# Attention and forward layer on one core: norms joined on GpSimd, the forward product in two pieces, x and q produced earlier, and the value products moved inside steps that hold a piece

## The chip, the cores and the metric

The kernel runs on one core of one Trainium2 chip. The metric is the device time of one execution in microseconds (us). TensorE (PE) multiplies matrices into PSUM, VectorE (DVE) reduces and takes statistics, ScalarE (ACT) does the exponentials and copies out of PSUM, GpSimd (POOL) does elementwise work in SBUF, and SyncE (SP) issues nearly all DMAs.

## What is computed

```python
# x: (8, 1024, 256) float32; 16 heads of 16, 4 groups of keys and values
def attn(x):
    q, k, v = x @ Wq, x @ Wk, x @ Wv          # k, v: 64 columns, each head group shared by 4 heads
    q, k = rope(q), rope(k)
    p = softmax(q @ k.T / sqrt(256))          # per head, 1024 x 1024
    return (p @ v).reshape(B, S, D) @ Wo
def ffn(x):
    return x @ (ternary(weight) * alpha).T + bias
x = x + layernorm(attn(layernorm(x)))
x = x + layernorm(ffn(layernorm(x)))
```

## The kernel before, in words

The eight rows of the batch are cut into halves of 512 queries: `Half(b, qc)`, 16 in all, worked off one after the other by `schedule`. A half has 32 **steps** (4 groups of keys and values, 8 tiles of 128 keys). Every engine walks through the same steps in an order written out by hand, and waits on semaphores for the others. In the text the halves are numbered 0 to 15; odd ones have `qc` 1.

In each step PE issues four **pairs**. A pair is one matmul into `smax` (L858, `maxima`: scores with queries on the partitions, 12 steps ahead, only to find each query's largest score) and one into `ring` (L902: scores with keys on the partitions). The two use different rows of the array and run side by side. VectorE takes two `row_max` reductions in a step (L1080, `reduce_max`), the first after the second pair, the second after the fourth; there are two buffers in `smax`, so the first pair of the next step waits for the first reduction of this one, and its third pair for the second. ScalarE takes the exponential of each `ring` tile (L765) in order. `ring` has three slots (`RING = 3`, `ring_free`): a matmul group that writes item n of the ring waits until ScalarE has read item n - 3. PE also issues the **values** of two steps ago (L880, `values`, probabilities times v into `pv`).

Everything else is done in **pieces** of the projections around the attention: parts of `XT` (x transposed), `Q`, `K`, `V` for a later half, and `WO` (output product), `HT` (transposes for the forward layer) and `FF` (forward product) for the half before. The tables `PRO`, `PRO1` and `EPI` say in which step a piece stands. A piece comes behind the second pair, writes one slot of the ring, and ScalarE copies it out. So the items of a step with a piece are pair 0, pair 1, piece, pair 2, pair 3, that is five. In a step without a piece the values are issued in two parts, behind the second and the fourth pair; in a step with one all at once behind the fourth (`values_at`).

Norms: VectorE takes the statistics of 4 tiles (8 for x) in `moments` (L1064), joins them there (L1068 to L1071), GpSimd takes the root (`root`, L368) and normalises (`normalise`, L375), and adds the residual (L454, L473). `A_MOM`, `Y_MOM`, `F_MOM`, `X_MOM` say in which steps the statistics of the attention output, of the sum behind it, of the forward output and of the next x are taken; `A_NORM`, `Y_NORM`, `F_NORM`, `X_NORM` where GpSimd follows. SP issues the loads of x and of the residual at the start of a half, and the store of the half before in step 31, where it waits for the forward norm.

Behind the last attention half stands a half without scores (`h.alone`), in which VectorE does what GpSimd does elsewhere, and nothing overlaps.

Of the kernel before, what the change touches and what calls it, by code (L numbers as in the profile page):

```python
# [80 lines left out]
       4: [("Q", 0, 0, 0)], 6: [("Q", 0, 0, 1)], 7: [("Q", 0, 1, 0)], 12: [("Q", 0, 1, 1)],  # L81
# [18 lines left out]
X_NORM_FIRST, X_NORM, A_NORM, Y_NORM, ACT_SPLIT, BIAS, F_NORM = 9, 15, 13, 17, 21, 26, 31  # L100
K_ROT, Q_ROT, Q1_ROT = 18, 22, 22
# [12 lines left out]
class Half:  # L114


    def __init__(self, b, qc, scores=True, maxima=STEPS, turned=range(1, HKV + 1), pro=None, pro1=None,
                 epi=None, base=0, first=0, steps=STEPS, load_x=None, mom=None, flush=True,
# [38 lines left out]
    def jobs(self, s):  # L157
# [5 lines left out]
        if self.epi is not None:  # L163
            out += EPI.get(s, [])
# [1041 lines left out]
```

## Time and profile before

| | |
|---|---|
| three runs | 1598.99, 1601.89 (median), 1608.09 us |
| the profiled execution | 1599.84 us, of which the span of its instructions is 1598.0 us |
| PE busy | 1465.5 us (92%) |
| VectorE busy | 1389.0 us (87%) |
| ScalarE busy | 1245.5 us (78%) |
| GpSimd busy | 594.1 us (37%) |
| chain that ended last | PE 51%, VectorE 36% |

Busy times are sums over the span. The chain is followed back from the last instruction, at each step to what released it, so its shares say whose work the time consisted of.

### The profile page before, as it was taken

The numbers are of one execution on the slowest core, as the hardware profiler recorded it, in microseconds if no ns is written. First come the engines' busy times: TensorE is split into PE (matmuls) and PEld (weight loads), VectorE is DVE, ScalarE is ACT, GpSimd is POOL, SyncE is SP. The second block draws the span as 40 slices with busy tenths as digits, with TensorE's granted clock in tenths as the row PEclk, the third lists the DMA queues.
The fourth block names the chain that finished last, engine by engine and source line by source line (L and its number), as shares of the span: only waits on it lengthen the run. The fifth ranks groups of instructions, "written<-read, shape, count | busy, mean of one in ns | idle before, by whom it ended". The sixth has DMA issues, their size and how long they took to land.

```text
span 1598.0 us, 30856 instructions
## 1 busy us (share of the span) xinstructions
PE 1465.5 (92%) x11746; PEld 461.9 (29%) x11746; DVE 1389.0 (87%) x1893; ACT 1245.5 (78%) x2484; POOL 594.1 (37%) x646
## 2 busy tenths in 40 slices
PE   6789999999999999999999999999999999999882
PEld 5122322323232332323222232322323232222221
DVE  5889898999989899899989999898888999999814
ACT  2178888888888788888888888887788888888771
POOL 4214053352615345161533525162451613422220
PEclk9589999999999999999999999999999999999996
DMA  3311302113030211214020220212112130201010
GB/s 117 98 24 33 99 20 72 31 56 81 23 86 26 89 39 50 54 32 113 22 79 22 68 71 27 80 28 91 35 37 67 32 87 17 85 16 41 16 41 20
DMA packets 72867, 84.83 MB, mean 53 GB/s; under 512 B 17584, under 2 KB 58416, under 8 KB 71280
## 3 DMA queue, kind: packets, MB, share of 16 engines
q1 hardware_dynamic: 71904, 82.08, 18.1%
q8 instruction: 93, 1.52, 0.4%
q10 hardware_dynamic: 816, 0.79, 0.1%
q14 instruction: 54, 0.44, 0.1%
HBM read 46.66 MB, written 24.64 MB: 45 GB/s over the span
## 4 chain that ended last, share of the span: by engine, by line
PE 51%; DVE 36%; DMA 4%; issue 3%; ACT 3%; POOL 2%; SPq 0%; POOLq 0%; ACTq 0%; DVEq 0%
DVE row_max L1080 27%; PE smax L858 18%; PE pv L880 16%; PE ring L976 4%; PE ring L902 3%; PE ring L949 3%; ACT probs L765 3%; DMA inv_rows<-inv_sums_dram 2%; PE ring L964 2%; DVE sy_bn L1064 1%; PE ring L926 1%; PE ring L982 1%; DVE sf_bn L1064 1%; DMA inv_sums_dram<-inv_sums 1%; PE ring L941 1%
## 5 line engine op out<-in xcount | busy, mean ns | idle before, releaser
L1080 DVE TENSOR_REDUCE row_max<-smax 128x1 f32<-128x1024 f32 x1024 | 1202.6, 1215 | 129.5 <-PE smax L858 126.6
L765 ACT ACTIVATE probs<-ring 128x512 f32<-128x512 f32 x2048 | 1106.3, 598 | 218.3 <-PE ring L902 209.6
L858 PE MATMUL smax<-k_rows,q_rows 48*128 48x512 f16 x2048 | 633.0, 390 | 69.3 <-DVE row_max L1080 61.7
L902 PE MATMUL ring<-q_rows,k_rows 50*128 50x512 f16 x2048 | 650.3, 385 | 5.5 <-DMA q_rows<-max_rows 3.2
L880 PE MATMUL pv<-probs,v_cols 128*32 128x256 f32 (+1 forms) x6000 | 601.7, 473 | 1.4 <-ACT heads L817 1.0
L858 PEld LDWEIGHTS smax<-k_rows,q_rows 48*128 48x128 f16 x2048 | 121.1, 94 | 580.6 <-DVE row_max L1080 307.9
L880 PEld LDWEIGHTS pv<-probs,v_cols 128*32 128x32 f32 x6000 | 118.7, 108 | 280.6 <-issue 160.6
L902 PEld LDWEIGHTS ring<-q_rows,k_rows 50*128 50x128 f16 x2048 | 134.7, 93 | 80.2 <-ACT probs L765 71.0
L483 POOL TENSOR_TENSOR attnT<-pairs,inv_rows 128x512 f32<-128x512 f32 x31 | 39.5, 1276 | 259.2 <-DMA inv_rows<-inv_sums_dram 259.2
L368 POOL TENSOR_TENSOR sa_rs<-sa_ve,m_half 128x4 f32<-128x4 f32 x16 | 16.3, 1018 | 243.4 <-DVE sa_ve L1071 243.4
L976 PE MATMUL ring<-wo_sb,attnT 128*128 128x256 f32 x256 | 74.1, 416 | 15.0 <-DVE attnT L483 10.5
L949 PE MATMUL ring<-xT,wq_sb 128*128 128x256 f32 x256 | 71.9, 407 | 5.1 <-ACT rot_in L750 5.1
L461 POOL TENSOR_TENSOR act_parts<-actT,act_parts 128x512 f16<-128x512 f32 x30 | 34.1, 1158 | 105.1 <-DVE act_parts L1143 105.1
L368 POOL TENSOR_TENSOR sf_rs<-sf_ve,m_half 128x4 f32<-128x4 f32 x16 | 16.3, 1016 | 132.2 <-DVE sf_ve L1071 132.2
L976 PEld LDWEIGHTS ring<-wo_sb,attnT 128*128 128x128 f32 x256 | 45.5, 197 | 45.7 <-issue 33.0
L949 PEld LDWEIGHTS ring<-xT,wq_sb 128*128 128x128 f32 x256 | 44.3, 191 | 32.1 <-issue 17.8
L467 POOL TENSOR_TENSOR act<-act,bias_sb 128x256 f32<-128x256 f32 x60 | 42.2, 735 | 23.6 <-ACT act L807 19.2
L750 ACT ACTIVATE rot_in<-ring 128x256 f32<-128x256 f32 x80 | 30.5, 383 | 21.4 <-DVE q_parts L447 6.7
L817 ACT ACTIVATE heads<-pv 128x512 f32<-128x512 f32 x64 | 38.4, 600 | 8.2 <-PE pv L880 8.0
L750 ACT ACTIVATE act<-ring 128x256 f32<-128x256 f32 x64 | 24.5, 383 | 25.7 <-PE ring L976 21.5
L982 PE MATMUL ring<-wfT,act_parts 128*128 128x256 f16 x256 | 40.2, 284 | 2.8 <-DVE act_parts L461 2.8
L1064 DVE BATCH_NORM_STATS2 sf_bn<-act 128x6 f32<-128x256 f32 x64 | 23.4, 408 | 18.5 <-POOL act L467 18.5
(126 smaller groups left out, 972.4 us busy)
## 6 DMA issues: line engine op xcount, KB each, us to landing
q_stage_dram<-q_parts SPq DMA_DIRECT2D x45, 256.0 KB, 2.5
q_rows<-q_stage_dram SPq DMA_DIRECT2D x30, 384.0 KB, 5.6
x_in<-in_L_attn_x SPq DMA_DIRECT2D x8, 1024.0 KB, 6.7
pairs<-heads SPq DMA_DIRECT2D x64, 128.0 KB
inv_rows<-inv_sums_dram SPq DMA_DIRECT2D x32, 256.0 KB
res<-in_L_attn_x SPq DMA_DIRECT2D x16, 512.0 KB, 4.4
out<-res SPq DMA_DIRECT2D x16, 512.0 KB, 3.0
k_rows<-k_stage_dram SPq DMA_DIRECT2D x64, 96.0 KB, 3.9
```

Of the source, the lines that this page charges most:

```text
L467: eng.tensor_tensor(act[:, t, :], act[:, t, :], bias_sb[:, :], ALU.add).then_inc(biased, 1)
L483: eng.tensor_tensor(attnT[:, pair % DT, :], pairs[:, pair % DT, :], inv_rows[:, pair % DT, :], ALU.mult)\
L750: eng.activation(dst, src, ACT.Copy).then_inc(ring_read, 1)
L765: eng.activation(probs[:, s % PSLOTS, j, :], ring[:, n % RING, :], ACT.Exp, scale=score_unit).then_inc(ring_read, 1)
L858: mm = eng.matmul(smax[:, side, c, :], q_rows[at:to, qc, kv * KVP + jp, qt * P:(qt + 1) * P], k_rows[at:to, kv, c * 512:(c + 1) * 512], st ...
L880: mm = eng.matmul(pv[j * VCOLS:(j + 1) * VCOLS, cols], v_cols[:, g, kt, :], probs[:, s % PSLOTS, j, cols], start=(kt == 0 and first == 0), ...
L902: eng.matmul(ring[:, n % RING, :], k_rows[at:to, g, kt * P:(kt + 1) * P], q_rows[at:to, h.qc, g * KVP + j // 2, :], start=True, stop=True)\
L949: mm = eng.matmul(dst[:, 0:HALF // 2], wq_sb[:, dt, a[1], :, :, :].rearrange("p i r h -> p (i r h)"), xT[:, dt, at:at + HALF // 2], start= ...
L976: mm = eng.matmul(dst[:, 0:D], attnT[:, dt, a[0] * P:(a[0] + 1) * P], wo_sb[:, dt, :], start=(dt == 0), stop=(dt == DT - 1))
L982: mm = eng.matmul(dst[:, 0:D], act_parts[:, m, dt, a[0] * P:(a[0] + 1) * P], wfT[:, dt, :], start=(k == 0), stop=(k == 2 * DT - 1))
L1064: eng.bn_stats(bn[:, i, :], src[:, i, :]).then_inc(mom, 1)
L1080: eng.tensor_reduce(row_max[:, g % 2, at:at + 1], smax[:, side, :, :].rearrange("p c n -> p (c n)"), AX.X, ALU.max).then_inc(max_read, 1)
```

## The change

`moments` keeps only the statistics. A new function `join` does on GpSimd what VectorE did behind them, in eight small operations ahead of the root; in the last half `join_here` keeps it on VectorE. The forward product has two pieces of two tiles (steps 25 and 27) in place of four of one. `HT` moves from steps 19 and 20 to 20 and 22, and the split into float16 parts follows each of them. All `Q` pieces move to steps 4 to 7, and the rotation of q on GpSimd from step 22 to step 8. The statistics of x move from steps 8 to 14 to steps 0 to 7. SP stores in step 3 of the next half, loads the residual in step 6, and loads x in step 5 of an even half, ahead of the `max_rows` transfers. Residual sums are added tile by tile. In the half at the end PE gets matmuls without use (`warm`), and the result is stored in four parts. And in a step with a piece the values are issued behind the third pair instead of the fourth.

```diff
-PRO = {... 4: [("Q", 0, 0, 0)], 6: [("Q", 0, 0, 1)], 7: [("Q", 0, 1, 0)], 12: [("Q", 0, 1, 1)],
+PRO = {... 4: [("Q", 0, 0, 0)], 5: [("Q", 0, 0, 1)], 6: [("Q", 0, 1, 0)], 7: [("Q", 0, 1, 1)],
...
-        12: [("Q", 1, 0, 0)], 14: [("Q", 1, 0, 1)], 15: [("Q", 1, 1, 0)], 16: [("Q", 1, 1, 1)]}
+        4: [("Q", 1, 0, 0)], 5: [("Q", 1, 0, 1)], 6: [("Q", 1, 1, 0)], 7: [("Q", 1, 1, 1)]}
...
-       19: [("HT", 0)], 20: [("HT", 1)],
-       24: [("FF", 0)], 25: [("FF", 1)], 26: [("FF", 2)], 27: [("FF", 3)]}
+       20: [("HT", 0)], 22: [("HT", 1)], 25: [("FF", 0, 2)], 27: [("FF", 2, 2)]}
...
-X_MOM_FIRST, X_MOM = (0, 1, 2, 5, 6, 7, 8, 8), (8, 9, 10, 11, 12, 12, 14, 14)
-A_MOM, Y_MOM, F_MOM = (9, 10, 11, 12), (15, 15, 16, 16), (29, 29, 30, 30)
+X_MOM_FIRST, X_MOM = (0, 1, 2, 5, 6, 7, 8, 8), (0, 1, 2, 3, 4, 5, 6, 7)
+A_MOM, Y_MOM, F_MOM = (9, 10, 11, 12), (15, 15, 16, 16), (27, 27, 29, 30)
...
-X_NORM_FIRST, X_NORM, A_NORM, Y_NORM, ACT_SPLIT, BIAS, F_NORM = 9, 15, 13, 17, 21, 26, 31
-K_ROT, Q_ROT, Q1_ROT = 18, 22, 22
+X_NORM_FIRST, X_NORM, A_NORM, Y_NORM, F_NORM = 9, 18, 13, 17, 31
+ACT_SPLIT, BIAS = {21: 0, 23: 1}, {26: (0, 1), 28: (2, 3)}
+X_LOAD_FIRST, X_LOAD, STORE, RES_LOAD = 13, 5, 3, 6
+K_ROT, Q_ROT_FIRST, Q_ROT, Q1_ROT = 18, 22, 8, 8
...
     def values_at(self, s):
 
-        return {3: ALL} if self.jobs_behind(s, 1) else {1: (0, 1), 3: (1, 2)}
+        return {2: ALL} if self.jobs_behind(s, 1) else {1: (0, 1), 3: (1, 2)}
...
+        def join(eng, st, n, mom, nth):
+
+            bn, mv, nm, ve, _, joined = st
+            at = nth * JOIN_OPS
+            eng.wait_ge(mom, (nth + 1) * n)
+            eng.tensor_tensor(mv[:, :, 0], bn[:, :, 1], bn[:, :, 4], ALU.add).then_inc(joined, 1)
+            eng.tensor_tensor(mv[:, :, 1], bn[:, :, 1], bn[:, :, 4], ALU.subtract).then_inc(joined, 1)
+            eng.tensor_tensor(ve[:, :], bn[:, :, 2], bn[:, :, 5], ALU.add).then_inc(joined, 1)
+            eng.wait_ge(joined, at + 3)
...
-            eng.tensor_tensor(res[:, :, :], res[:, :, :], act[:, :, :], ALU.add).then_inc(a_norm, 1)
...
+            for t in range(ST):
+                eng.wait_ge(a_norm, RAISED + nth * (ST + 1) + 2 + t)
+                eng.tensor_tensor(res[:, t, :], res[:, t, :], act[:, t, :], ALU.add).then_inc(y_added, 1)
...
+                    if h.late is not None and s == STORE:
+                        lb, lq = h.late
+                        eng.wait_ge(f_norm, RAISED + (lb * 2 + lq + 1) * (ST + 2))
+                        eng.dma_start(out[lb, lq * HALF:(lq + 1) * HALF, :].rearrange("(t p) d -> p t d", p=P),
+                                      res[:, :, :]).then_inc(stored, 16)
+                    if h.epi is not None and s == RES_LOAD:
+                        load_res(*h.epi)
+                    if h.load_x is not None and h.pro is not None and s == h.x_load:
+
+                        eng.wait_ge(ring_full, h.done("XT", 1, 1))
+                        load_x(h.load_x)
...
+                        for t in range(a[1]):
+                            for k in range(2 * DT):
+                                m, dt = k // DT, k % DT
+                                at = (a[0] + t) * P
+                                mm = eng.matmul(dst[:, t * D:(t + 1) * D], act_parts[:, m, dt, at:at + P],
+                                                wfT[:, dt, :], start=(k == 0), stop=(k == 2 * DT - 1))
...
+WARM_AT = {2: 44, 12: 38, 22: 16}
```

PE's order around a `WO` piece, before: the values (`pv`) stand behind both pairs of `smax` and `ring` matmuls, and the next step's two pairs and its piece follow.

```order
L976 MATMUL ring<-wo_sb,attnT 128x256 [waits divided,ring_read]
L976 MATMUL ring<-wo_sb,attnT 128x256
L858 MATMUL smax<-k_rows,q_rows 128x512 [waits max_read]
L902 MATMUL ring<-q_rows,k_rows 128x512 [waits ring_read]
L858 MATMUL smax<-k_rows,q_rows 128x512
L902 MATMUL ring<-q_rows,k_rows 128x512 [waits ring_read]
L880 MATMUL pv<-probs,v_cols 32x512 [waits ring_read]
L880 MATMUL pv<-probs,v_cols 32x512 x3
L858 MATMUL smax<-k_rows,q_rows 128x512 [waits max_read]
L902 MATMUL ring<-q_rows,k_rows 128x512 [waits ring_read]
```

The same place of the changed kernel, up to the next `WO` piece (L1053 is L976 of before, L933 is L858, L979 is L902, L955 is L880).

```order
L1053 MATMUL ring<-wo_sb,attnT 128x256
L933 MATMUL smax<-k_rows,q_rows 128x512 [waits max_read]
L979 MATMUL ring<-q_rows,k_rows 128x512 [waits ring_read]
L955 MATMUL pv<-probs,v_cols 32x512 [waits ring_read]
L955 MATMUL pv<-probs,v_cols 32x512 x3
L933 MATMUL smax<-k_rows,q_rows 128x512
L979 MATMUL ring<-q_rows,k_rows 128x512 [waits ring_read]
L933 MATMUL smax<-k_rows,q_rows 128x512 [waits max_read]
L979 MATMUL ring<-q_rows,k_rows 128x512 [waits ring_read]
L933 MATMUL smax<-k_rows,q_rows 128x512
L979 MATMUL ring<-q_rows,k_rows 128x512 [waits ring_read]
L1053 MATMUL ring<-wo_sb,attnT 128x256 [waits divided,ring_read]
```

Between the values and the next piece there were two pairs; now there are three, and the piece still waits (`ring_read`) for the exponential of the first of them.

GpSimd's order between the last statistics of the attention output and the residual sum, before and, in the second fence, in the changed kernel (`sa_` are that norm's statistics).

```order
L368 TENSOR_TENSOR sa_rs<-sa_ve,m_half 128x4 [waits a_mom]
L375 TENSOR_SCALAR act<-act,sa_nm,sa_rs 128x256 [waits a_norm]
L375 TENSOR_SCALAR act<-act,sa_nm,sa_rs 128x256 x3
L454 TENSOR_TENSOR res<-res,act 128x1024 [waits a_norm,res_loaded]
```

```order
L405 TENSOR_TENSOR sa_mv<-sa_bn 128x4 [waits a_mom]
L406 TENSOR_TENSOR sa_mv<-sa_bn 128x4
L407 TENSOR_TENSOR sa_ve<-sa_bn 128x4
L409 TENSOR_SCALAR sa_nm<-sa_mv 128x4 [waits sa_joined]
L410 TENSOR_SCALAR sa_ve<-sa_ve 128x4
L411 TENSOR_SCALAR sa_mv<-sa_mv 128x4
L413 TENSOR_TENSOR sa_mv<-sa_mv 128x4 [waits sa_joined]
L415 TENSOR_TENSOR sa_ve<-sa_ve,sa_mv 128x4 [waits sa_joined]
L398 TENSOR_TENSOR sa_rs<-sa_ve,m_half 128x4 [waits sa_joined]
L423 TENSOR_SCALAR act<-act,sa_nm,sa_rs 128x256 [waits a_norm]
```

Eight operations now stand on GpSimd between VectorE's last statistics and the root, where there were none.

## Rows read from the trace of the kernel before

**Rows 1.** The page: busy time, share of the span and instructions of each engine.
```profile
PE 1465.5 (92%) x11746; PEld 461.9 (29%) x11746; DVE 1389.0 (87%) x1893; ACT 1245.5 (78%) x2484; POOL 594.1 (37%) x646
```

**Rows 2.** Windows of halves 7, 8 and 11: length, busy time, clock.
```profile
core 0: us, PE busy (x) PEld busy (x) DVE busy (x) ACT busy (x) POOL busy (x), PEclk, DMA share, GB/s
724.90:816.98 92.08, 87.79 (x718) 28.16 (x716) 85.81 (x124) 76.98 (x154) 39.07 (x46) 1.00 0.21 60
816.98:909.95 92.97, 88.96 (x718) 26.85 (x716) 84.54 (x106) 78.12 (x157) 38.19 (x40) 1.00 0.18 51
1094.83:1193.49 98.66, 92.81 (x718) 29.21 (x716) 85.96 (x124) 76.95 (x154) 39.06 (x46) 0.95 0.20 56
```

**Rows 3.** Timeline: an `HT` piece with the pair behind it; four reductions.
```profile
501.60 0.66 PE L970 MATMUL ring<-ident,act 128*128 128x128 f32 x4
...
502.19 0.39 PE L858 MATMUL smax<-k_rows,q_rows 48*128 48x512 f16 x1
...
505.42 4.60 DVE L1080 TENSOR_REDUCE row_max<-smax 128x1 f32<-128x1024 f32 x4
```

**Rows 4.** Timeline of a `WO` step of half 7: start, duration, idle before and its releaser.
```profile
755.77 0.39 PE L902 MATMUL ring<-q_rows,k_rows 50*128 50x512 f16 x1
...
756.26 1.08 ACT L765 ACTIVATE probs<-ring 128x512 f32<-128x512 f32 x2 [0.52 <-PE ring L902]
...
756.30 1.13 PE L976 MATMUL ring<-wo_sb,attnT 128*128 128x256 f32 x4
...
757.37 0.39 PE L902 MATMUL ring<-q_rows,k_rows 50*128 50x512 f16 x1
...
757.60 0.38 PE L902 MATMUL ring<-q_rows,k_rows 50*128 50x512 f16 x1
...
757.90 1.07 PE L880 MATMUL pv<-probs,v_cols 128*32 128x512 f32 x8
758.90 0.09 PEld L858 LDWEIGHTS smax<-k_rows,q_rows 48*128 48x128 f16 x1 [0.84 <-issue]
```

**Rows 5.** Timeline of an `XT` step: an exponential, and the pair that waits for it.
```profile
826.46 0.59 ACT L765 ACTIVATE probs<-ring 128x512 f32<-128x512 f32 x1
...
827.10 0.09 PEld L902 LDWEIGHTS ring<-q_rows,k_rows 50*128 50x128 f16 x1 [0.39 <-ACT probs L765]
```

**Rows 6.** Timeline of half 7: the weight loads of a `V` piece.
```profile
728.05 0.97 PEld L964 LDWEIGHTS ring<-wv_sb,xT 128*128 128x128 f32 x8 [0.42 <-issue]
```

**Rows 7.** Timeline: a fourth pair, and the reduction that waits for it.
```profile
830.25 0.38 PE L858 MATMUL smax<-k_rows,q_rows 48*128 48x512 f16 x1
...
830.66 1.22 DVE L1080 TENSOR_REDUCE row_max<-smax 128x1 f32<-128x1024 f32 x1 [0.30 <-PE smax L858]
```

**Rows 8.** Timeline: VectorE joins a norm, then a reduction, then the pair behind it.
```profile
763.59 0.38 DVE L1068 BATCH_NORM_AGGREGATE sa_mv<-sa_bn 128x2 f32<-128x6 f32 x4
...
764.15 2.35 DVE L1080 TENSOR_REDUCE row_max<-smax 128x1 f32<-128x1024 f32 x2
...
765.42 0.39 PE L858 MATMUL smax<-k_rows,q_rows 48*128 48x512 f16 x1 [1.07 <-DVE row_max L1080]
```

**Rows 9.** The page: the group of VectorE's statistics of the forward output, busy, mean ns.
```profile
L1064 DVE BATCH_NORM_STATS2 sf_bn<-act 128x6 f32<-128x256 f32 x64 | 23.4, 408 | 18.5 <-POOL act L467 18.5
```

**Rows 10.** Groups of GpSimd's instructions: busy us, mean ns.
```profile
L467 POOL TENSOR_TENSOR act<-act,bias_sb 128x256 f32<-128x256 f32 x60 | 42.2, 735 | 23.6 <-ACT act L807 19.2 <-PE ring L902 4.4
...
L375 POOL TENSOR_SCALAR act<-act,sa_nm,sa_rs 128x256 f32<-128x256 f32 x60 | 32.4, 554 | 1.6
...
L368 POOL TENSOR_TENSOR sa_rs<-sa_ve,m_half 128x4 f32<-128x4 f32 x16 | 16.3, 1018 | 243.4 <-DVE sa_ve L1071 243.4
...
L693 POOL MEMSET m_half<- 128x8 f32 x1 | 0.1, 105 | 0.0
```

**Rows 11.** Windows: everything behind the last attention half.
```profile
1553.60:1598.00 44.40, 10.77 (x40) 7.84 (x40) 17.71 (x53) 5.22 (x11) 3.03 (x3) 0.65 0.11 33
```

**Rows 12.** The page: DMA issues, KB each, us to landing.
```profile
x_in<-in_L_attn_x SPq DMA_DIRECT2D x8, 1024.0 KB, 6.7
```

More of the change, by code:

```diff
@@ L109, with turn_of, rot_at, split_at @@
 SPLIT_ALL = sum(SPLIT_OPS)
+def turn_of(row, what):
+    return (("K", "Q0", "Q1") if row <= 1 else ("Q0", "K", "Q1")).index(what)
+def rot_at(row, what):
+    return row * ROT_ALL + sum(6 if w else 3 for w in ((0, 1, 1) if row <= 1 else (1, 0, 1))[:turn_of(row, what)])
+def split_at(row, what):
+    return row * SPLIT_ALL + 2 * turn_of(row, what)
+JOIN_OPS = 8
 SPLIT_ACT = DT
@@ L129, in __init__ @@
         self.steps = range(first, steps)
+        self.late = late
         self.load_x = load_x
-        self.mom = mom if mom is not None else load_x if scores else None
+        self.mom = mom
         self.early = pro is not None and mom is not None
@@ L441, in split_q @@
             src, hi, lo = rot_out[:, :, :], q_parts[:, 0, :, a, :], q_parts[:, 1, :, a, :]
[L442 to L443 removed]
+            before = split_at(row, Q_HALF[a])
+            eng.wait_ge(rot_step, rot_at(row, Q_HALF[a]) + ROT_OPS[1 + a])
             at_least(eng, q_staged[a], row * 16 * NBLK)
@@ L488, in roots @@
             if h.mom is not None and s == h.x_norm:
-                root(eng, st_x, KT, x_mom, x_norm, h.mom)
+                join(eng, st_x, KT, x_mom, h.mom)
+                root(eng, st_x, KT, x_norm)
             if h.epi is not None:
@@ L494, in roots @@
                     if s == at:
-                        root(eng, st, ST, mom, norm, nth)
+                        if h.alone:
+                            eng.wait_ge(mom, (nth + 2) * ST + 2)
+                        else:
+                            join(eng, st, ST, mom, nth)
+                        root(eng, st, ST, norm)
         def between(eng, h, s):
@@ L543, in stage_q @@
             def stage_q(b, qc):
-                before = b * SPLIT_ALL + sum(SPLIT_OPS[:1 + qc])
+                before = split_at(b, Q_HALF[qc])
                 at_least(eng, q_loaded[qc], b * 16 * 2)
@@ L663, in half @@
                         stage_k(h.pro)
-                    if h.epi is not None and s == STEPS - 1:
+                    if h.epi is not None and s == STEPS - 1 and h.alone:
                         eb, eq = h.epi
-                        eng.wait_ge(f_norm, RAISED + (eb * 2 + eq + 1) * (ST + 2))
-                        eng.dma_start(out[bass.ds(eb, 1), eq * HALF:(eq + 1) * HALF, :]
-                                      .rearrange("a (t p) d -> p (a t) d", p=P), res[:, :, :])\
-                           .then_inc(stored, 16)
+                        for t in range(ST):
+                            at = eq * HALF + t * P
+                            eng.wait_ge(last_added, t + 1)
+                            eng.dma_start(out[eb, at:at + P, :], res[:, t, :]).then_inc(stored, 16)
                 if h.alone and h.pro is not None:
@@ L711, in half @@
                         take_v(h, h.b + 1, g)
-                    if h.alone and h.pro is not None and s == Q_ROT:
+                    if h.alone and h.pro is not None and s == Q_ROT_FIRST:
                         rotate_first_q(eng, h, 1, ALU.add, rot_other)
@@ L823, in _, with warm @@
             eng.wait_ge(consts, CONSTS)
-            for _ in range(WARM):
-                eng.matmul(smax[:, 0, 0, 0:P], ident[:, :], ident[:, :], start=True, stop=True)
+            def warm(n):
+                for _ in range(n):
+                    eng.matmul(smax[:, 0, 0, 0:P], ident[:, :], ident[:, :], start=True, stop=True)
+            warm(WARM)
             eng.wait_ge(squared, 2)
@@ L891, in half @@
                     parts = h.values_at(s) if (h.scores and s >= LAG) or (h.flush and s < LAG) else {}
+                    if h.alone and h.epi is not None and s in WARM_AT:
+                        warm(WARM_AT[s])
                     for i, j in enumerate(JORDER):
```

192 lines of the change are left out of this document (108 added, 84 removed).

## Prediction

> **What bounds the kernel now.** The page comes first: PE 92% busy, VectorE 87%, ScalarE 78% [rows 1]. No engine stands out, so the question is who waits for whom inside a step, and for that I read windows of single halves, then the timeline. Half 7 took 92.08 us with VectorE busy 85.81, half 8 took 92.97 with 84.54 [rows 2]. In a step without a piece nothing but VectorE counts: four reductions in a row take 4.60, one alone 1.22, so they follow each other every (4.60 - 1.22) / 3 = 1.13 us, a step is 2.26, and the next step's first pair starts 1.27 after the start of the reduction that it waits for [rows 3, 7, 8]. 32 such steps would be 72.3; a half takes 20 more.
>
> A step with a piece is PE's. In the `WO` step the pairs start 0.23 apart, the piece 0.53 after the first pair, takes 1.06, the values start 0.30 behind the fourth pair and take 1.00, and the step is 758.90 - 755.77 = 3.13 long [rows 4]. An `HT` or `XT` piece is 0.59 [rows 3], a `V` piece at least the 0.97 of its weight loads, taken as 1.04 [rows 6]. Two latencies link the engines. An exponential starts 756.26 - 755.77 = 0.49 after its pair [rows 4], and PE may write into the slot 827.10 - 826.46 = 0.64 after the exponential started [rows 5]. So a pair's slot is read, and PE released, 1.13 after the pair started. And a reduction starts 0.41 to 0.48 after its pair, say 0.45 [rows 7].
>
> **The values between third and fourth pair.** This is the costliest part, and it is a loss. With three slots, a piece (item n) waits for the read of item n - 3, which is the fourth pair of the step before. Before, that pair stood ahead of 1.00 of values, so its read was long done when the next piece came. Now the order is values, fourth pair, two pairs, piece: PE reaches the piece 0.23 + 0.53 = 0.76 after the fourth pair, but is released only at 1.13. From piece to piece it is 1.06 + 0.30 + 1.00 + 1.13 = 3.49 in place of 3.13 for `WO` and `Q`, about the same for `V` and `K`, and 3.02 for `XT`, against 2.95 or so now (its fourth pair waits for the ring today [rows 5]).
>
> There is a second loss, where a run of pieces begins. VectorE is the bound there; in a saturated step its first reduction starts 2.26 - 1.27 = 0.99 after the first pair, its second 2.12 after it. With the values ahead of the fourth pair, that pair starts at 0.53 + 1.06 + 0.30 + 1.00 = 2.89, the reduction at 3.34: the run's first `WO` costs VectorE's chain 1.22. Before, the first reduction of the next step was the one delayed, to 3.13 + 0.23 + 0.45 = 3.81 against 3.26: 0.55. For `HT` it is 0.76 against 0.37.
>
> The sum for a half, each piece at what it adds to 2.26. Odd half, now: run `V`x4, `Q`x4, `WO`x4 in steps 0 to 11: 1.22 + 11 x 1.23 = 14.7; two lone `HT` 1.5; two lone `FF` of two tiles (piece taken as 1.0, near `WO`) 2 x 1.15 = 2.3; in all 18.5. Before, five runs: 5 entries, 2.4, and 13 followers (`V` 3 x 0.85, `WO` and `Q` 6 x 0.87, `HT` and `FF` 4 x 0.69), 10.5; in all 12.9. Even half, now: `XT`x4, `Q`x4, `WO`x4: 0.76 + 3 x 0.76 + 8 x 1.23 = 12.9, `K`x2 2.4, `HT` and `FF` 3.8: 19.1; before, by the same count, 13.9. So pieces cost 5.6 more in an odd half, 5.2 more in an even one, though two steps fewer hold one.
>
> **The joins, and what VectorE does in the open.** A join held VectorE from 763.59 to 764.15, 0.56 [rows 8]. Three leave each half, and x's eight-tile one about 0.9 every second half: 2.5 or 1.7 gained, all of it in steps where VectorE was the bound. What is left of its small work must now stand in steps 11, 12, 15, 16, 19, 21 to 23, 27, 29 and 30, at the end of a run or without a piece: ten tiles' statistics at 23.4 / 64 = 0.37 [rows 9], 3.7, and the row maxima's split, the inverses and the casts. Those are what rows 2 leave: 85.81 - 72.3 - 20 x 0.37 - 2.5 = 3.6, of which two thirds, 2.3, lie there. That is 6.0 in the open. Before it was 92.08 - 72.3 - 12.9 = 6.9 and 92.97 - 72.3 - 13.9 = 6.8. So 0.8 to 0.9 a half is gained; the rest of the 2.5 is eaten because y's statistics lose the pieces they stood beside.
>
> Net: odd half +4.7, even half +4.4. Halves 1 to 13 hold everything: 7 x 4.7 + 6 x 4.4 = **+59**.
>
> **The other parts.** In half 0 eight pieces stand in short runs and x's join lengthens a wait that PE has there: +4. Halves 14 and 15 have only `WO`, `HT` and `FF`: +1. GpSimd's eight new operations have no row of their kind. Below lies a memset of 128x8, 105 ns, above the root on 128x4, 1018 ns, which is a power; sums of 128x256 take 735 [rows 10]. I take 0.2 each, near the memset, since the size is the memset's, and 0.1 for each of four waits: 2.0. Then y's first sum is ready 2.0 + 1.1 + 2.2 (four times 554) + 1.5 (two of 735) = 6.8 after the last statistics, and VectorE asks for it three steps later, 6.8 in an odd half: nothing to 0.2, +1. At 0.1 each it is hidden, at 1.0 it is the third rival. The rotation of q (10.9 us on GpSimd by its groups) begins in step 8 and has four steps of 3.5 before `A_NORM`. The store and the residual's load leave SP's queue at the half's edge, and no row has PE waiting for them.
>
> Half clock: half 11 ran at 0.95 and took 98.66 against the 92.08 of its like [rows 2]. Such drops came behind the long statistics of steps 30 and 31, which now are short; over all halves I estimate 11 us (half 11 alone 98.66 - 92.08 = 6.6, a few others 1 to 2 each), of which I count 8 as gained. Behind the last half there are 44.40 us with a clock of 0.65 [rows 11]; matmuls for nothing keep it up, and the store in four parts saves half a microsecond; 16 of them overhang their gap by about one. With 10.77 us of PE there and a third of it to gain at most, -4.
>
> The Trainium skill speaks against the join (GPSIMD Engine Reference, 4.1 Engine selection): elementwise sums belong on VectorE, since GpSimd is some two times slower with two inputs. [...] Rows 10 agree that a sum on GpSimd is slow; no run here shows the small ones.
>
> Sum: 59 + 4 + 1 + 1 - 8 - 4 = +53 on 1599.84, the profiled execution's time, which is 2 us below the median of 1601.89: **1653 us**.
>
> **Rivals.** (a) Neither wait of the moved values binds: ScalarE has the fourth pair read in time and VectorE does not miss it. The wait is 11 x 0.36 = 4.0 of an odd half's sum and 3 x 0.36 + 8 x 0.36 = 4.0 of an even one's, the entries 2.6 and 2.5. Each half then changes by -1.9 or -2.1, 26 in all; half 0 loses 1 instead of 4, the rest stays, and the sum is -26 - 9: faster, **1565**. It decides where the piece comes later than 1.13 behind the fourth pair; today's rows give 0.76. (b) The ring wait alone is missing: 59 - 13 x 4.0 = 7, less the 6 of the other parts, **1601**. (c) GpSimd's small operations cost like the root: the join is 8.2, VectorE stands over 6 us in step 15 of 15 halves, **1750** or more. (d) The 1 MB load of x now stands ahead of the `max_rows` transfers of step 5, which PE needs three steps later. It lands after 6.7 [rows 12]; three steps of 3.5 leave 10, but were the queue slower, five halves would stall 2 to 4 us each, with a clock drop: 15 to 20 more, **1671**.
> The skill (DMA: Bandwidth & Descriptors, Queues, rings and completion order) says that an engine consumes its descriptors in ring order, which is what makes (d) possible.
> (e) The parts cancel or do nothing: within 0.5%.
>
> **How the numbers follow.** Main case 0.60, (a) 0.18, (b) and (e) 0.08, (c) 0.05, (d) 0.09. The main case alone reaches from 1630 (clock and tail gain 20, pieces 15% cheaper) to 1672. The range 1575 to 1680 leaves out most of (a), all of (c) and little else. 0.5%, 8 us, is about what a measurement of this kernel can tell from no change. Faster 0.18, same 0.08, slower 0.74.
>
> **What would show it.** In the trace after: `WO` steps in a run 3.4 to 3.5 apart; the piece's weight load idle some 0.4 with ScalarE as releaser; reductions waiting for PE longer than before; odd halves near 97; VectorE's busy time down some 35 us, with no join on it outside the ends; joins of about 2 us on GpSimd. Wrong if pieces follow each other every 3.1, or if VectorE stands in step 15 waiting for y's sum.

## The result

Slower, as forecast. Four runs of the changed kernel gave 1655.3 to 1658.45 us, median 1656.6, against 1601.66 for the kernel before on the same chip: a ratio of 1.034, 95% interval 1.031 to 1.037. The forecast was 1653 us, range 1575 to 1680.

The page of the changed kernel: busy time, then the groups that answer to [rows 1, 9, 10].

```profile
PE 1473.9 (89%) x12182; PEld 490.2 (30%) x12182; DVE 1347.9 (81%) x1565; ACT 1247.2 (75%) x2454; POOL 686.9 (41%) x1115
...
PE 56%; DVE 27%; ACT 8%; POOL 4%; issue 4%; DMA 1%; SPq 0%; POOLq 0%; DVEq 0%; ACTq 0%
...
L1161 DVE TENSOR_REDUCE row_max<-smax 128x1 f32<-128x1024 f32 x1024 | 1202.1, 1213 | 233.3 <-PE smax L933 232.8
...
L405 POOL TENSOR_TENSOR sa_mv<-sa_bn 128x4 f32<-128x4 f32 x15 | 3.1, 206 | 150.1 <-DVE sa_bn L1141 150.1
...
L1053 PEld LDWEIGHTS ring<-wo_sb,attnT 128*128 128x128 f32 x256 | 43.6, 189 | 51.3 <-ACT probs L835 46.6
```

The same two groups of the kernel before:

```profile
L1080 DVE TENSOR_REDUCE row_max<-smax 128x1 f32<-128x1024 f32 x1024 | 1202.6, 1215 | 129.5 <-PE smax L858 126.6
...
L976 PEld LDWEIGHTS ring<-wo_sb,attnT 128*128 128x128 f32 x256 | 45.5, 197 | 45.7 <-issue 33.0 <-ACT probs L765 8.6
```

VectorE has 41 us less to do [rows 1], yet the kernel is longer: VectorE now stands 233 us waiting for a pair of `smax`, where it stood 127. The weight load of `WO` is idle 51 us, 46.6 of it with the exponential as releaser. Not all of that is lost, since it was idle 45.7 us before as well, mostly for nothing that the profile shows ("issue"). The loss is better seen on PE itself: its idle time ahead of the `WO` matmuls is 18.1 us, 16.5 of it for the exponential, and 1.9 us in e1 below, where only the place of the values is set back.

Windows of halves 7 and 8, and of everything behind the last half (columns as in [rows 2]).

```profile
759.08:855.98 96.90, 87.92 (x733) 28.89 (x732) 83.44 (x97) 76.99 (x152) 46.13 (x80) 1.00 0.17 47
855.98:954.18 98.20, 88.31 (x733) 27.24 (x732) 81.41 (x89) 78.38 (x154) 43.46 (x66) 1.00 0.21 58
1613.70:1656.40 42.70, 30.52 (x268) 28.40 (x268) 17.82 (x60) 5.00 (x12) 3.03 (x3) 0.94 0.16 47
```

The odd half took 96.90 us (forecast 96.8), the even one 98.20 (forecast 97.4), the end 42.70 against 44.40 of [rows 11] (measured there from 1553.60; from the last exponential, as here, it was 46.4).

The timeline of `WO` steps in half 7, which answers to [rows 4, 5]. The fourth pair is the one at 789.64 and again at 793.12, behind the values; the two pairs that follow it 0.23 apart belong to the next step.

```profile
789.64 0.60 PE L979 MATMUL ring<-q_rows,k_rows 50*128 50x512 f16 x2
...
790.74 1.13 PE L1053 MATMUL ring<-wo_sb,attnT 128*128 128x256 f32 x4 [0.28 <-ACT probs L835]
...
792.12 1.06 PE L955 MATMUL pv<-probs,v_cols 128*32 128x512 f32 x8
...
793.12 0.60 PE L979 MATMUL ring<-q_rows,k_rows 50*128 50x512 f16 x2
...
793.54 1.23 DVE L1161 TENSOR_REDUCE row_max<-smax 128x1 f32<-128x1024 f32 x1 [1.13 <-PE smax L933]
...
793.58 0.60 ACT L835 ACTIVATE probs<-ring 128x512 f32<-128x512 f32 x1 [0.75 <-PE ring L979]
...
794.23 0.73 PEld L1053 LDWEIGHTS ring<-wo_sb,attnT 128*128 128x128 f32 x4 [0.78 <-ACT probs L835]
```

Pieces stand at 790.74 and 794.23, 3.49 us apart. From the fourth pair (793.12) to the start of its exponential it is 0.46, to the piece that may then overwrite its slot 1.11. ScalarE itself is idle 0.75 before that exponential, while PE is still at the values and the pair, and then PE stands until ScalarE has read the slot: the two take turns where they overlapped before.

### The profile page after: what moved, and what is told of

It reads as the page before. It is cut to its first block, busy times and chain, and to the rows that moved or that the text cites. A ratio compares the mean times of both kernels' runs of the same rounds, so it can differ in the third digit from the quotient of the medians.

```text
span 1656.4 us, 31812 instructions
## 1 busy us (share of the span) xinstructions
PE 1473.9 (89%) x12182; PEld 490.2 (30%) x12182; DVE 1347.9 (81%) x1565; ACT 1247.2 (75%) x2454; POOL 686.9 (41%) x1115
## 4 chain that ended last, share of the span: by engine, by line
PE 56%; DVE 27%; ACT 8%; POOL 4%; issue 4%; DMA 1%; SPq 0%; POOLq 0%; DVEq 0%; ACTq 0%
DVE row_max L1161 22%; PE pv L955 20%; PE smax L933 17%; ACT probs L835 7%; PE ring L1053 4%; PE ring L1026 4%; PE ring L979 2%; PE ring L1041 2%; PE ring L1061 2%; DVE sy_bn L1141 1%; PE ring L1003 1%; PE ring L1018 1%; PE ring L1047 1%; POOL act L423 1%; DVE sf_bn L1141 1%
## 5 line engine op out<-in xcount | busy, mean ns | idle before, releaser
L1161 DVE TENSOR_REDUCE row_max<-smax 128x1 f32<-128x1024 f32 x1024 | 1202.1, 1213 | 233.3 <-PE smax L933 232.8
L933 PE MATMUL smax<-k_rows,q_rows 48*128 48x512 f16 x2048 | 635.9, 390 | 94.2 <-DVE row_max L1161 81.0
L979 PE MATMUL ring<-q_rows,k_rows 50*128 50x512 f16 x2048 | 632.2, 384 | 0.8 <-ACT probs L835 0.2
L955 PE MATMUL pv<-probs,v_cols 128*32 128x256 f32 (+1 forms) x6240 | 605.2, 460 | 13.2 <-ACT heads L889 12.8
L933 PEld LDWEIGHTS smax<-k_rows,q_rows 48*128 48x128 f16 x2048 | 137.4, 94 | 610.3 <-DVE row_max L1161 324.1
L955 PEld LDWEIGHTS pv<-probs,v_cols 128*32 128x32 f32 x6240 | 123.3, 108 | 292.4 <-issue 204.8
L979 PEld LDWEIGHTS ring<-q_rows,k_rows 50*128 50x128 f16 x2048 | 139.3, 94 | 57.2 <-ACT probs L835 29.2
L1053 PE MATMUL ring<-wo_sb,attnT 128*128 128x256 f32 x256 | 71.5, 403 | 18.1 <-ACT probs L835 16.5
L1053 PEld LDWEIGHTS ring<-wo_sb,attnT 128*128 128x128 f32 x256 | 43.6, 189 | 51.3 <-ACT probs L835 46.6
L503 POOL TENSOR_TENSOR res<-res,act 128x256 f32<-128x256 f32 x60 | 41.8, 730 | 0.0
L1041 PE MATMUL ring<-wv_sb,xT 128*128 128x64 f32 x256 | 34.6, 280 | 6.0 <-ACT probs L835 6.0
```

The source lines that it names most:

```text
L503: eng.tensor_tensor(res[:, t, :], res[:, t, :], act[:, t, :], ALU.add).then_inc(y_added, 1)
L933: mm = eng.matmul(smax[:, side, c, :], q_rows[at:to, qc, kv * KVP + jp, qt * P:(qt + 1) * P], k_rows[at:to, kv, c * 512:(c + 1) * 512], st ...
L955: mm = eng.matmul(pv[j * VCOLS:(j + 1) * VCOLS, cols], v_cols[:, g, kt, :], probs[:, s % PSLOTS, j, cols], start=(kt == 0 and first == 0), ...
L979: eng.matmul(ring[:, n % RING, :], k_rows[at:to, g, kt * P:(kt + 1) * P], q_rows[at:to, h.qc, g * KVP + j // 2, :], start=True, stop=True)\
L1041: mm = eng.matmul(dst[:, t * HKV * HD:(t + 1) * HKV * HD], xT[:, dt, at:at + P], wv_sb[:, dt, :], start=(dt == 0), stop=(dt == DT - 1))
L1053: mm = eng.matmul(dst[:, 0:D], attnT[:, dt, a[0] * P:(a[0] + 1) * P], wo_sb[:, dt, :], start=(dt == 0), stop=(dt == DT - 1))
```

## The experiments

All times are medians of four to seven runs. "Base" in the text is the changed kernel without the moved values (e1). The kernel before, run on the same chips, had medians of 1602.86 (e1 to e4), 1605.22 (e5 to e8) and 1596.86 us (e9 to e12). So a few us between runs of different groups mean nothing by themselves; there the ratio to the kernel before counts (given with its 95% interval), or the length of a half in the trace.

### e1: the changed kernel, values behind the fourth pair

```diff
-        return {2: ALL} if self.jobs_behind(s, 1) else {1: (0, 1), 3: (1, 2)}
+        return {3: ALL} if self.jobs_behind(s, 1) else {1: (0, 1), 3: (1, 2)}
```

> The changed kernel with the values behind the fourth pair again in steps with a piece; everything else as changed. Ring wait and late fourth pair together are then gone. By the terms of the prediction an odd half goes from 18.5 to 11.8 us of pieces, an even one from 19.1 to 12.6, halves 14 and 15 lose about 4 each and half 0 about 3, 97 us in all: 1656 - 97 = 1559 us, with WO pieces 3.13 us apart and the piece's weight load no longer idle for ScalarE. Rival: the loss lies in the other parts (joins on GpSimd, order of x and q, forward product in two pieces), and the moved values are worth under 20 us: 1640 us or more.

**1544.18 us**, 0.964 of the kernel before (0.960 to 0.969). This one line costs 112 us, where the terms of the prediction gave 97, and without it the change is a gain of 59. A group of e1's page, then its windows of halves 7 and 8:

```profile
L1161 DVE TENSOR_REDUCE row_max<-smax 128x1 f32<-128x1024 f32 x1024 | 1206.6, 1215 | 108.9 <-PE smax L933 106.1
```

```profile
706.38:795.74 89.36, 86.46 (x733) 28.15 (x732) 84.19 (x97) 77.17 (x153) 46.27 (x80) 1.00 0.18 51
795.74:886.10 90.36, 87.59 (x733) 26.88 (x732) 82.37 (x89) 78.25 (x154) 43.54 (x66) 1.00 0.23 63
```

VectorE's wait for pairs falls from 233.3 to 108.9 us, which is more than the whole 112. `WO` pieces are at 734.54 and 737.68, 3.14 apart.

### e2: the kernel before, with that line alone

The edit is the reverse of e1's, made in the kernel before.

> The kernel before with one line changed: in a step with a piece the values stand behind the third pair. Nothing else of the change. By the same two terms: an odd half has entries at 0.67 (V, WO, Q) and 0.39 (HT, FF) and followers at 0.36 (WO, Q, V) or 0.07 (HT, FF), 6.3 us; an even one 5.5 us; half 0 3 us, halves 14 and 15 2.8 us each: 1602 + 86 = 1688 us (1665 to 1700, since the stretches of low clock may change). Rival: the values cost only beside the other parts of the change: 1602 to 1625 us.

**1713.67 us**, 1.070 (1.064 to 1.076): 111 us lost, the same as in the changed kernel. The loss is the line's own and needs nothing else of the change. The sum had 86; the next two runs say which term was too small.

### e3 and e4: the two terms apart

```diff
+        if not self.jobs_behind(s, 1):
+            return {1: (0, 1), 3: (1, 2)}
+        beside = self.jobs_behind(s - 1, 1) + self.jobs_behind(s + 1, 1)
+        return {3: ALL} if beside else {2: ALL}                           # e3
...
+        return {2: ALL} if self.jobs_behind(s - 1, 1) else {3: ALL}       # e4
```

> The changed kernel, with the values behind the third pair only in steps whose neighbours hold no piece (the two HT and the two FF steps of a half). There no piece follows within a step, so there is no ring wait, only the late fourth pair: 2 x 0.39 + 2 x 0.65 = 2.1 us a half over the kernel without it, 32 us over 15.5 halves: 1559 + 32 = 1591 us. Rival (the ring wait is the whole cost, a late fourth pair costs nothing): 1559 us, the same as without the move.

> The changed kernel, with the values behind the third pair only in steps whose step before holds a piece too; first and lone pieces have them behind the fourth. The ring wait then stands from the third piece of a run on, and no run begins with a late fourth pair: 10 x 0.36 us in an odd half, 3.0 in an even one, 0.7 in halves 14 and 15, 45 us in all: 1559 + 45 = 1604 us, with WO pieces 3.49 us apart except the first two of a run. Rival (only the late fourth pair costs, where VectorE is the bound): 1559 to 1565 us and pieces 3.13 us apart.

e3: **1577.43 us**, 0.985 (0.980 to 0.990), 33 over base where 32 were expected. e4: **1615.64 us**, 1.009 (1.006 to 1.012), 71 over base where 45 were expected. Both terms are real: in e3 no piece follows another, so there is no ring wait, and it still pays.

In e3 PE's waits for VectorE's reductions are 63.1 us against 41.6 in e1, and its waits for an exponential 1.8 against 1.1: what it pays is VectorE's lateness.

The lengths of single steps, from first exponential to first exponential, medians over halves 1 to 13, show where e4's surplus stands (odd halves; worked out from the traces):

```
steps             base    e4     changed
0 to 3  (V)       12.43   13.38  13.74
4 to 7  (Q)       12.57   14.27  14.27
8 to 11 (WO)      12.53   13.95  13.95
12 (no piece)      2.27    3.13   3.13
20 to 23 (HT)     10.37   10.37  11.09
24 to 28 (FF)     13.84   13.79  15.37
```

A `WO` follower costs 0.36, as forecast. Step 12, which holds no piece, costs 0.86 more (1.09 when steps are measured from first pair to first pair, since the first exponential is 0.23 late from the run's second step on and on time again behind it): the run's last fourth pair is late, and VectorE, idle for a part of every step of the run, gets its work only behind it.

The `V` row must be read with care. Between e4 and the changed kernel lies the late fourth pair of the run's first step, but also one ring wait more, that of the run's second piece, and one ring wait is 0.36, the whole difference. So the beginning of a run costs nothing. From first pair to first pair step 0 of an odd half takes 3.09 in the base and 3.10 in the changed kernel. Half 7, changed kernel, steps 0 and 1, then the same of e1:

```profile
758.61 0.37 PE L979 MATMUL ring<-q_rows,k_rows 50*128 50x512 f16 x1
...
761.71 0.38 PE L933 MATMUL smax<-k_rows,q_rows 48*128 48x512 f16 x1
...
762.59 0.66 PE L1041 MATMUL ring<-wv_sb,xT 128*128 128x64 f32 x4 [0.28 <-ACT probs L835]
```

```profile
705.90 0.37 PE L979 MATMUL ring<-q_rows,k_rows 50*128 50x512 f16 x1
...
708.99 0.39 PE L979 MATMUL ring<-q_rows,k_rows 50*128 50x512 f16 x1
```

VectorE at the end of the run in half 7 of the changed kernel, then in e1:

```profile
798.51 1.21 DVE L1161 TENSOR_REDUCE row_max<-smax 128x1 f32<-128x1024 f32 x1
800.52 1.22 DVE L1161 TENSOR_REDUCE row_max<-smax 128x1 f32<-128x1024 f32 x1 [0.81 <-PE smax L933]
801.78 0.18 DVE L1179 TENSOR_SCALAR max_parts<-row_max 128x16 f16<-128x16 f32 x1
...
802.08 0.42 DVE L1141 BATCH_NORM_STATS2 sa_bn<-act 128x6 f32<-128x256 f32 x1
802.42 2.34 DVE L1161 TENSOR_REDUCE row_max<-smax 128x1 f32<-128x1024 f32 x2
```

```profile
740.92 1.23 DVE L1161 TENSOR_REDUCE row_max<-smax 128x1 f32<-128x1024 f32 x1
742.51 1.23 DVE L1161 TENSOR_REDUCE row_max<-smax 128x1 f32<-128x1024 f32 x1 [0.37 <-PE smax L933]
743.77 0.17 DVE L1179 TENSOR_SCALAR max_parts<-row_max 128x16 f16<-128x16 f32 x1
...
744.08 0.42 DVE L1141 BATCH_NORM_STATS2 sa_bn<-act 128x6 f32<-128x256 f32 x1
744.41 2.33 DVE L1161 TENSOR_REDUCE row_max<-smax 128x1 f32<-128x1024 f32 x2
```

The second row of each is step 11's last reduction, and the last row the first reductions of step 12. Step 11's first pair was at 796.84 in the one and 740.27 in the other, so its last reduction starts 3.68 and 2.24 behind it, while step 12's first pair stands 3.48 and 3.13 behind it: VectorE enters step 12 1.1 us later. Step 13's first pair waits for it, 3.36 behind step 12's (803.68 - 800.32) against 2.27 (745.67 - 743.40).

### e6 and e12: is the ring wait a matter of distance?

```diff
+        return {0: ALL} if self.jobs_behind(s - 1, 1) and s % KT != LAG else {2: ALL}   # e6
...
-        return {2: ALL} if self.jobs_behind(s, 1) else {1: (0, 1), 3: (1, 2)}
+        return {2: (0, 1), 3: (1, 2)} if self.jobs_behind(s, 1) else {1: (0, 1), 3: (1, 2)}   # e12
```

> The changed kernel (1656 us), where a step with a piece whose step before holds one too has its values behind the first pair: the order is pair, values, pair, piece, pair, pair, so that 1.0 us of values stands between the fourth pair of one step and the piece of the next, while the fourth pair is as late in its step as in the changed kernel (3.1 against 2.9 us). Steps 2, 10 and 18, and first and lone pieces, are as changed. If the ring wait is what such steps pay, they go from 3.49 to 3.15 to 3.25 us: about 10 of them in an odd half and 9 in an even one, 13 x 2.8 = 36 us less, about 1620 us. Rival (the late fourth pair, by which VectorE starts late, is the whole cost, and the ring wait only falls into it): 1656 us or more.

> The changed kernel (1656 us), where in a step with a piece the values are cut in two, the first part behind the third pair, the second behind the fourth. From the fourth pair to the next piece there are then 0.30 + 0.5 + 0.53 = 1.3 us, more than the 1.13 us after which its slot is free: no ring wait. Cutting costs PE one more change of matmul, 0.2 us or so, a step is about 3.3 us instead of 3.49, and the fourth pair is half as late. Against the kernel without the move: 13 followers x 0.17 + 1.2 for lone and first pieces and ends of runs, 3.4 us a half, 50 us: about 1595 us. Rival (the wait grows with the values that are ahead of the fourth pair, with no point from which it sets in): half of 112 us, 1600 us, but with the piece's weight load idle for ScalarE by about half of 0.4 us.

e6: **1632.98 us**, 1.018 (1.011 to 1.024), 24 less than the changed kernel where 36 were expected. Timeline of a `WO` follower in e6:

```profile
774.19 0.73 PEld L1055 LDWEIGHTS ring<-wo_sb,attnT 128*128 128x128 f32 x4 [0.23 <-ACT probs L837]
...
775.36 0.38 ACT L822 ACTIVATE act<-ring 128x256 f32<-128x256 f32 x1 [0.43 <-PE ring L1055]
...
775.71 0.38 PE L935 MATMUL smax<-k_rows,q_rows 48*128 48x512 f16 x1
775.80 0.09 PEld L981 LDWEIGHTS ring<-q_rows,k_rows 50*128 50x128 f16 x1
```

The piece follows its second pair (773.88) by the usual 0.32, so its wait is gone, with the fourth pair as late as ever. Now it is the next step's first pair (775.80) that waits a little, for the slot from which `WO` is copied at 775.36. The next piece came at 777.43, 3.24 later: of 0.36 some 0.25 are back.

e12: **1606.81 us**, 1.006 (1.003 to 1.009); 1595 was expected. PE's timeline:

```profile
769.14 0.39 PE L979 MATMUL ring<-q_rows,k_rows 50*128 50x512 f16 x1
769.46 0.64 PE L955 MATMUL pv<-probs,v_cols 128*32 128x256 f32 x8
770.03 0.39 PE L979 MATMUL ring<-q_rows,k_rows 50*128 50x512 f16 x1
...
770.56 0.73 PEld L1053 LDWEIGHTS ring<-wo_sb,attnT 128*128 128x128 f32 x4 [0.42 <-ACT probs L835]
```

The fourth pair stands at 769.14 and the piece at 770.56, 1.42 later and 0.53 behind its own first pair (770.03): no wait. The weight load's idle time of 0.42 is the one that e1 has as well ("0.42 <-issue"); that a releaser is named is no sign of a loss. The step is 770.56 - 767.18 = 3.38 long, 0.24 more than in e1, the price of cutting the values. So the wait follows the distance between fourth pair and piece: 0.76 waits 0.35, 1.42 does not. The rival with a wait that grows with the values does not fit.

### e5: joins back on VectorE

```diff
-                            if h.alone and sum(now) == ST:
+                            if sum(now) == ST:
                                 join_here(st_a, ST, a_mom, nth_epi)
...
-                join(eng, st_x, KT, x_mom, h.mom)
+                eng.wait_ge(x_mom, (h.mom + 1) * (2 * KT + 2))
```

> The changed kernel without the moved values (1544 us), with every join back on VectorE, in the steps where the last statistics stand now (12, 16 and 30, and 7 for x); GpSimd waits for it and takes the root. By the prediction a join holds VectorE for 0.56 us (0.87 for x) in steps where VectorE is the bound: 3 x 0.56 = 1.7 a half, and 0.87 in every second half, x's in step 7 beside a piece for nothing: 15 x 1.7 = 25, 1544 + 25 = 1569 us. Half 0 gets back the 1.2 us by which GpSimd's x join is the longer one, so 1568. Rival (the join on GpSimd gains nothing, since the chain of statistics, join, root and sum is what VectorE waits for): 1544 us or less.

**1571.80 us**, 0.979 (0.973 to 0.985): 27.6 over base where 25 were expected, of which 2.2 are a slower start (below). Odd halves are 2.0 longer, even ones 1.2. Step 11 of half 0, where PE waits for x's norm, is 6.1 us instead of 9.1.

### e7: statistics of the forward output later

```diff
-A_MOM, Y_MOM, F_MOM = (9, 10, 11, 12), (15, 15, 16, 16), (27, 27, 29, 30)
+A_MOM, Y_MOM, F_MOM = (9, 10, 11, 12), (15, 15, 16, 16), (29, 29, 30, 30)
```

> The changed kernel without the moved values (1544 us), with the statistics of the forward output in steps 29, 29, 30, 30 as before, in place of 27, 27, 29, 30. Steps 29 and 30 hold no piece, so each has 0.37 us more of VectorE in the open; step 27 and the one behind it get 0 to 0.7 back: 0.35 to 0.74 us a half, 1549 to 1555 us. If the stretches of low clock of the kernel before came from long steps 30 and 31, some of them come back behind the edge of a half, up to 11 us more, 1566. Rival (the low clock had another cause): no step at a half's edge over 3.5 us.

**1544.91 us**, 0.963 (0.957 to 0.969), no change where 5 to 11 us more were expected. Steps 24 to 28 lost 0.7 and steps 29 to 31 gained 0.5: VectorE is the bound around a lone piece too, and a lone piece hides nothing. No stretch of low clock came back, so the two tiles alone do not cause it.

### e8 and e9: the rotation of k, and VectorE's small operation

```diff
-K_ROT, Q_ROT_FIRST, Q_ROT, Q1_ROT = 18, 22, 8, 8
+K_ROT, Q_ROT_FIRST, Q_ROT, Q1_ROT = 20, 22, 8, 8     # e8; 22 in e9
```

> The changed kernel without the moved values (1544 us), with the rotation of k on GpSimd in step 20 instead of 18. In even halves VectorE's row maxima split in step 19, a 128x16 operation of 0.17 us elsewhere, takes 1.1 us while GpSimd runs the rotation's sums of 128x512, and step 20 is 3.57 us long there against 2.95 in odd halves. If the two engines hold each other up, the small operation is 0.17 again and 7 even halves lose 0.6 us each: 1540 us. Rival (the long operation is late for another reason, or the pause only moves): 1544 us and step 20 still about 3.5 us.

> The changed kernel without the moved values (1544 us), with the rotation of k on GpSimd in step 22, behind the first part of the forward input's split (21), which waits for the HT piece of step 20. Moved to step 20 the rotation had begun at the same time as before, right behind the norm, since nothing between them waits; behind step 21's split it can't. If the rotation's sums hold VectorE's small operation up, step 20 of even halves is 2.95 us instead of 3.57, and 7 x 0.6 = 4 us go: 1540 us. Rival (the small operation is long for another reason): 1544 us, and the 1.15 us stays at the same place in each even half.

e8: **1545.98 us**, 0.963 (0.957 to 0.969), and nothing was tried by it: GpSimd had nothing to wait for between its norm and the rotation, and began it at the same moment. e9: **1547.25 us**, 0.969 (0.967 to 0.971). VectorE's group of the split in e1, then in e9:

```profile
L1179 DVE TENSOR_SCALAR max_parts<-row_max 128x16 f16<-128x16 f32 x64 | 20.4, 319 | 2.2
```

```profile
L1179 DVE TENSOR_SCALAR max_parts<-row_max 128x16 f16<-128x16 f32 x64 | 14.5, 227 | 2.2
```

The six operations of 1.15 us in e1 are all gone, and step 20 of even halves is 2.95 instead of 3.57 us. But the rotation now lies on GpSimd ahead of the forward input's second part, and steps 24 to 28 of even halves grew from 13.88 to 15.06. The mechanism is confirmed; this place for the rotation is no gain, and the 1540 us that were expected missed that cost.

### e10: no matmuls for nothing at the end

```diff
-                    if h.alone and h.epi is not None and s in WARM_AT:
-                        warm(WARM_AT[s])
```

> The changed kernel without the moved values (1544 us), and without the matmuls for nothing behind the last half, where the stretch took 46.4 us before and takes 42.7 us now. The prediction gave the matmuls 3.5 of these and the store in four parts 0.5: 1547 to 1548 us, with a clock of about 0.65 in the stretch. Rival (the four pieces at the end and the store are the gain, the clock is worth nothing there, since the engines wait for each other): 1544 us.

**1547.58 us**, 0.968 (0.966 to 0.970). The stretch behind the last half of e10, and of e1:

```profile
1501.38:1546.20 44.82, 13.21 (x76) 9.19 (x72) 17.92 (x60) 5.58 (x12) 3.26 (x4) 0.65 0.14 45
```

```profile
1499.70:1542.50 42.80, 30.52 (x268) 28.41 (x268) 17.83 (x60) 5.34 (x12) 3.26 (x4) 0.94 0.15 47
```

The stretch is 2.0 us longer without the matmuls: that is what a clock of 0.94 instead of 0.65 is worth here, though PE's own work is only a quarter of the stretch.

### e11: the pieces that seemed better, together

```diff
+                if h.early:
+                    eng.wait_ge(x_mom, (h.mom + 1) * (2 * KT + 2))
...
+                            if h.early and sum(now) == KT:
+                                join_here(st_x, KT, x_mom, h.mom, h.mom)
```

> The changed kernel without the moved values, with the rotation of k in step 22 and x's first two joins on VectorE, where half 0 stands waiting for them (step 11 of half 0 took 9.1 us with GpSimd's join and 6.1 us with VectorE's). 1544 - 4 - 3 = 1537 us. If the rotation's place is worth nothing, 1541 us.

**1547.11 us**, 0.968 (0.966 to 0.970), where 1537 was expected. Half 0 gained 2.3 us over base (89.1 against 91.4), and the rotation's place cost more than that (even halves 90.8 against 90.2). By their ratios e11 and e1 can't be told apart (0.966 to 0.970 and 0.960 to 0.969); nothing here speaks for a version beyond e1, the one to keep.

## Why the prediction was right

The spans differ by 58.4 us: the start 2.5, half 0 5.7, halves 1 to 13 54.5, halves 14 and 15 -0.6, the end -3.7. The same window of halves 1 to 13 of the kernel before, of the changed kernel, and of e1:

```profile
165.60:1378.43 1212.83, 1158.13 (x9309) 360.34 (x9308) 1103.53 (x1473) 1007.51 (x2015) 492.83 (x537) 0.99 0.19 54
```

```profile
173.80:1441.17 1267.37, 1145.21 (x9517) 365.73 (x9516) 1069.17 (x1192) 1009.33 (x1988) 570.26 (x932) 1.00 0.18 51
```

```profile
167.38:1334.85 1167.47, 1130.76 (x9517) 358.23 (x9516) 1080.88 (x1192) 1009.03 (x1989) 571.52 (x932) 1.00 0.20 55
```

- **The ring wait** (forecast 0.36 for each follower, 4.0 a half): right. 1.11 measured from pair to free slot, 3.49 from piece to piece. Against e1, from first pair to first pair, the followers of an odd half cost 4.2 in the changed kernel: 0.36 each, but 0.58 and 0.42 in steps 5 and 6, where the transposes of the maxima stand in the ring too. Those of an even half cost 3.9. (The rival (a) takes 0.36 off for each `XT` follower, where the sum itself has 3.02 - 2.95 = 0.07; steps 1 to 3 measured 0.07, 0.32 and 0.07.) e6 and e12 show that it goes when 1.0 or 0.5 us of values stand between the fourth pair and the piece, so its cause is shown.
- **The late fourth pair** (forecast 2.6 and 2.5 a half): right as a mechanism, too small. Measured, in the same way, 3.3 and 4.0: 0.01 (`V`) or -0.26 (`XT`) in the step where a run begins, 1.09 in the step behind the `WO` run and 1.05 in the one behind the `K` pair, 0.31 to 0.37 for each `HT`, 0.75 for each `FF`. The step that failed is "the run's first `WO` costs VectorE's chain 1.22", against 0.55 before: it put 0.67 where a run begins. There PE is what the steps wait for, and nothing was lost. The delay comes due where the run ends: its last fourth pair is late, ahead of small work and with no further piece to hide it, at 1.1 instead of 0.67. Both terms together are 7.5 and 8.0 a half where the sum had 6.6 and 6.5, 15 us over halves 1 to 13.
- **The other parts** (forecast -1.9 and -2.1 a half): -2.7 each (e1's 89.38 and 90.23 against 92.08 and 92.91), 9 us more gained than forecast, which hid more than half of that error; that the time came out within 6 us of the forecast is in part luck. The joins are worth 2.0 and 1.2 of it (e5; forecast gross 2.5 and 1.7). The even half has less: with the joins on GpSimd its step 20 takes 3.57 us in place of 2.95 (see e9). How the remaining 0.7 and 1.5 divide between the two-tile product, `Q`'s place and the later `HT` wasn't tried.
- **The join on GpSimd** (forecast 2.0 us): 815.70 to 817.76 in half 7, 2.06, at 206 ns for one operation; VectorE waits 0.8 us in all for the sum of y. The rival (c) is out. The Trainium skill (GPSIMD Engine Reference, 4.1 Engine selection) would leave such sums on VectorE. Here 25 us speak against it, since VectorE was the bound and nobody waited for the longer chain, except in half 0.
- **Clock inside the halves** (forecast -8): in the kernel before, halves 4, 5, 11 and 12 have a granted clock of 0.95 to 0.98 and are 10.8 us longer than their like; in the changed kernel halves 1 to 13 have 1.00, and the 10.8 are gone. The reason given, the long statistics of steps 30 and 31, is not shown. e7 put them back without the joins: nothing. e5 has one such edge, step 0 of half 7 (4.5 us, the half's clock 0.98), behind a step 31 of 3.4 us; before, step 31 took 3.7 in nearly every half, and only four halves of the thirteen show a lower clock. That the joins there matter, or both together, stays open.
- **The end** (forecast -4): -3.7, of it 2.0 by the clock (e10) and not the 3.5 given to it. The other 1.7 were not tried one by one; the store in four parts had been given 0.5.
- **The start** (not in the sum): 2.5 later. Window of 10 us in the changed kernel, then in e1:

```profile
20.00:30.00 10.00, 9.59 (x62) 6.75 (x60) 3.62 (x18) 3.73 (x9) 0.00 (x0) 0.68 0.12 28
```

```profile
20.00:30.00 10.00, 9.53 (x80) 8.10 (x79) 4.78 (x16) 4.47 (x11) 1.68 (x1) 0.92 0.11 28
```

The code there is the same and the granted clock isn't. Of the fourteen profiled executions eight reach half 0 after 75.4 to 76.8 us, with a clock of 0.84 to 0.98 in this window, and six after 77.8 to 78.3, with 0.68 to 0.71, whatever their edit, so this part belongs to the execution and not to the change.
- **Half 0** (forecast +4): +5.7, of which 4.1 are the moved values (95.5 us against 91.4 in e1). In the rest x's join, 2.1 us on GpSimd where VectorE took 1.0, lies in the open ahead of step 11, which took 9.9 us in the changed kernel, with a clock of 0.71 around it, 9.1 in e1 and 6.7 before.
- **Halves 14 and 15** (forecast +1): -0.6. The moved values cost 7.3 there (171.9 us against 164.6 in e1), and the other parts gained 8.0 (172.6 before). How these divide wasn't tried.

The rivals: (a) and (b) are out by e3, e4 and e12, (c) by the join's length, (d) since half 12, which loads no x, took 98.1 us like the even halves that do.

## What to carry to other kernels

In a ring of n slots, a new order inside one step is a new distance between a write and the write n items later. Work that stands between them is what hides the reader's latency, here 1.11 us; moving it away costs as much time as is uncovered, at each item, with no engine busier than before. A producer that is moved behind long work costs nothing while something else sets the pace of the steps, here the run of pieces on PE; the delay comes due where the run ends, here 1.1 us in the step behind it. And a change of many parts should be timed without its smallest one: 59 us of gain were hidden under one line that lost 112.

## What the runs showed of the hardware

VectorE's 128x16 operation took 0.17 us in 44 of its 64 places in e1. It took 1.15 us in step 19 of six even halves, while GpSimd ran a sum of 128x512, and 0.42 us in 14 places, while GpSimd ran a sum of 128x256 (0.73 us). The two rows in half 8 of e1:

```profile
853.97 1.27 POOL L452 TENSOR_TENSOR rot_mul<-rot_in,cs_k 128x512 f32<-128x512 f32 x1
...
854.12 1.15 DVE L1179 TENSOR_SCALAR max_parts<-row_max 128x16 f16<-128x16 f32 x1
```

It begins 0.15 behind GpSimd's and ends (855.27) 0.03 behind GpSimd's end (855.24), and so do the 14, 0.03 behind the end of their sum. When e9 took the sums of 128x512 away, the six were 0.17 again and the 14 stayed. Reductions out of PSUM ran beside the same sums at their usual 1.21 to 1.22. So a tiny operation can cost what is left of its neighbour on GpSimd.

The Trainium skill (SBUF — State Buffer, SBUF: two separate sides) states that VectorE and GpSimd share a pair of ports: a VectorE operation that uses both its ports, or reads two tensors in SBUF, and one on GpSimd lock each other out, and whichever starts first holds the pair for its whole length. The trace agrees with such a lock, in the ends 0.03 apart; which port mode the 128x16 operation ran in, no run here shows.
